# Adding a table's high and low sums on TensorE, with three pieces a table instead of four

**Profiler page.** The page is one execution under the profiler, slowest core; times in us unless marked ns, Lnnn a source line. Parts: engine busy times, 40 slices in busy tenths (PEclk is TensorE's granted clock), DMA queues, the critical chain, the costliest instruction groups (busy, mean ns, idle before and its releaser), DMA issues.

```text
span 471.5 us, 11708 instructions; the slowest of 8 cores (467.3 to 471.5 us)
## 1 busy us (share of the span) xinstructions
PE 410.0 (87%) x4468; PEld 309.4 (66%) x4468; DVE 425.4 (90%) x630; ACT 419.8 (89%) x495; POOL 322.0 (68%) x176
## 2 busy tenths in 40 slices
PE   1886699889997979998898988899898999899997
PEld 1553466567765658775677656676566877667785
DVE  6799499999999999999999999999999999999332
ACT  3886979999999999999999999999999999997134
POOL 7007677767787888888857877888798766786000
PEclk9997979999999979999999999999998999999999
DMA  7796556665766766656856677567677674616000
GB/s 196 234 301 205 167 134 173 201 211 158 219 169 160 203 180 189 210 162 161 233 151 204 176 206 213 168 186 186 156 210 177 202 211 144 178 15 193 2 1 1
DMA packets 40788, 80.70 MB, mean 171 GB/s; under 512 B 28302, under 2 KB 28431, under 8 KB 40604
## 3 DMA queue, kind: packets, MB, share of 16 engines
q1 hardware_dynamic: 21276, 74.69, 49.5%
q0 software_dynamic: 19456, 5.25, 11.4%
HBM read 79.56 MB, written 0.36 MB: 170 GB/s over the span
## 4 chain that ended last, share of the span: by engine, by line
DVE 28%; ACT 24%; PE 24%; issue 20%; DMA 3%; SPq 0%; DVEq 0%; ACTq 0%
PE ps L592 15%; ACT absolute L757 10%; DVE parts L987 9%; ACT counts L748 9%; DVE onehot_p L937 5%; DVE onehot_c L945 5%; DVE parts L978 3%; PE ps L578 3%; DMA raw_first<-counted 3%; ACT parts L764 2%; PE ps L639 2%; PE ps L660 2%; DVE newest L999 2%; DVE feats L431 1%; ACT staging L806 1%
## 5 line engine op out<-in xcount | busy, mean ns | idle before, releaser
L526 POOL DMA_INDIRECT rows<-table,look x160 | 313.4, 1959 | 108.7 <-issue 67.2
L592 PE MATMUL ps<-counts,parts 128*128 128x256 fp8e3 x2156 | 286.5, 281 | 0.0
L748 ACT CAST counts<-ps 128x990 int32<-128x990 f32 (+1 forms) x198 | 220.2, 1146 | 13.5 <-PE ps L578 9.5
L592 PEld LDWEIGHTS ps<-counts,parts 128*128 128x128 f16 x2156 | 197.3, 98 | 50.6 <-issue 0.3
L578 PE MATMUL ps<-onehot_c,onehot_p 60*128 60x99 bf16 x1892 | 81.1, 212 | 28.6 <-ACT counts L748 17.4
L578 PEld LDWEIGHTS ps<-onehot_c,onehot_p 60*128 60x128 bf16 x1892 | 50.7, 97 | 64.5 <-ACT counts L748 34.2
L987 DVE SCALAR_TENSOR_TENSOR parts<-raw_first,coef,parts 128x1792 f16<-128x1792 f32 (+1 forms) x44 | 81.4, 1851 | 2.0 <-ACT parts L764 1.6
L987 DVE SCALAR_TENSOR_TENSOR parts<-raw_last,coef,parts 128x1792 f16<-128x1792 f32 (+1 forms) x44 | 81.3, 1850 | 1.5 <-ACT parts L764 1.1
L937 DVE TENSOR_TENSOR onehot_p<-iota_by_lane,place 128x1280 bf16<-128x1280 bf16 (+1 forms) x110 | 80.9, 736 | 0.7
L757 ACT ACTIVATE absolute<-raw_first 128x1792 bf16<-128x1792 f32 (+1 forms) x43 | 65.1, 1515 | 7.8 <-DMA raw_first<-counted 7.6
L945 DVE TENSOR_TENSOR onehot_c<-column_c,weighted_s 128x990 bf16<-128x990 bf16 (+1 forms) x110 | 66.4, 604 | 0.0
(11 more groups left out here) (62 smaller groups left out, 188.8 us busy)
## 6 DMA issues: line engine op xcount, KB each, us to landing
raw_first<-counted SPq DMA_DIRECT2D x33, 896.0 KB
raw_last<-counted SPq DMA_DIRECT2D x33, 896.0 KB
raw_first<-counted SPq DMA_DIRECT2D x11, 448.0 KB
raw_last<-counted SPq DMA_DIRECT2D x11, 448.0 KB
rows<-table,look POOLq DMA_INDIRECT x160
wt<-w_top SPq DMA_DIRECT2D x1, 1536.0 KB, 8.1
bottom_cols<-bottom_rest SPq DMA_DIRECT2D x1, 579.5 KB
wt<-w_top SPq DMA_DIRECT2D x1, 512.0 KB, 9.7
```

The costliest lines, as they stand in the source:

```text
L526: nc.gpsimd.indirect_dma_start(rows[:, n % RING, l % SUMS, :], None, tables[n // TILES], bass.IndirectOffsetOnAxis(ap=look[:, n, l:l + 1]. ...
L592: mm = nc.tensor.matmul(acc[t % 2][:, 0:B], parts[:, j, :], count_bytes[t % 2][:, j % COLS, 0:B, j // COLS], start=(j == 0), stop=(j == SP ...
L748: nc.scalar.copy(counts[t % 2][:, :, u * UG * GS:(u * UG + g) * GS].rearrange("p c (g h s) -> p h g c s", h=HALVES, s=HS), unit_ps[n % 2][ ...
```

**Starting point.**

| | value |
|---|---|
| time, median of 3 runs | 471.63 us (471.51 to 471.76) |
| the profiled execution | 473.05 us, span of its slowest core 471.5 us |
| spans of the 8 cores | 467.3 to 471.5 us |
| busy share of the span | TensorE 87%, VectorE 90%, ScalarE 89%, GpSimd 68% |
| chain of waits that ended last | VectorE 28%, ScalarE 24%, TensorE 24%, issue 20%, DMA 3% |
| DMA | 80.70 MB, mean 171 GB/s |

**Task.**

```python
x = mlp(dense_x, bot)                              # 13 -> 512 -> 256 -> 64, relu
pooled = vmap(lambda tab, ix: take(tab, ix, axis=0).sum(axis=1))(tables, indices)   # 26 x 2048 x 64
Tcat = concatenate([x[:, None, :], transpose(pooled, (1, 0, 2))], axis=1)          # 27 vectors a sample
Z = einsum('bim,bjm->bij', Tcat, Tcat)
R = concatenate([x, Z[:, li, lj]], axis=1)         # the pairs below the diagonal: 64 + 351 values
return mlp(R, top)                                 # 415 -> 512 -> 256 -> 1, relu, sigmoid at the end
```

**Patch.** The accumulator is scaled and taken out whole (128 x 256) by ScalarE. TensorE adds the high and low halves with two constant matrices of ones and zeros, one for each half of the samples, so that the sum of each half lands in the partitions where it is placed, and VectorE places both halves with one multiplication by a mask. GpSimd builds the constants at the start. A table is split into pieces of 35, 35 and 28 rows instead of 28, 28, 28 and 14, and the slots of the bounds, the high and low steps, the placing and the gathered sums move. At the end, the order of TensorE's work is changed: half of the early products of the top network now stand behind the last pairwise products, and the last two chunks of the first top layer are no longer split into two halves of the samples. Left out below are the new semaphores and waits on them that follow from the names.

```diff
@@ -38,7 +38,7 @@
 LANES = 2
 UG = 5
 FIELDS = 3
-PIECES = (28, 28, 28, 14)
+PIECES = (35, 35, 28)
 HI_ON_ACT = (2,)
 
 SUMS = 4
...
@@ -255,9 +257,12 @@
         bound = sb(ctx, "bound", [P, C, NP + 2])
         top = sb(ctx, "top", [P, C, 2])
         coef = sb(ctx, "coef", [P, C, 2])
-        lo_part = sb(ctx, "lo_part", [D, B])
-
-        y = lo_part[0:1, :]
+        scaled = sb(ctx, "scaled", [P, B])
+
+        adding = sb(ctx, "adding", [P, TILES, P])
+        own_tile = sb(ctx, "own_tile", [P, TILES, 1])
+
+        y = scaled[0:1, :]
 
 
         feats = sb(ctx, "feats", [P, CHUNKS, B])
...
@@ -306,7 +311,7 @@
         gram_bank, last_banks = 6, [[4, 5], [6, 7]]
         LAST_STAGES = [FCH - 1, FCH - 2] if FCH % 2 else [FCH - 2, FCH - 1]
 
-        max_ps, bag_ps = banks[7][:, 0:P], banks[7][0:D, B:B + P]
+        max_ps, bag_ps, pooled_ps = banks[7][:, 0:P], banks[7][0:D, B:B + P], banks[7][:, B + P:B + 2 * P]
 
         bot_loads = [(dense_cols[:, :], dense_w_bot0), (bottom_cols[:, :], bottom_rest)]
         top_loads = [(wt0[:, :, :], w_top0), (wt1[:, :, :], w_top1)]
...
@@ -328,38 +333,40 @@
         summed_slot = [-(-FIRST_ROW[q + 1] // ROWS_PER_UNIT) - 1 for q in range(NP)]
 
 
-        hi_slot = {3: 0, 6: 1, 8: 2, UNITS: 3}
-        lo_slot = {4: 0, 7: 1, UNITS: 2, UNITS + 1: 3}
-        second_hi_slot = {4: 0, 6: 1, 8: 2}
-        second_lo_slot = {5: 0, 7: 1}
+        hi_slot = {4: 0, 7: 1, UNITS: 2}
+        lo_slot = {5: 0, 8: 1, UNITS + 1: 2}
         assert all(slot > summed_slot[q] for slot, q in hi_slot.items()) and len(hi_slot) == len(lo_slot) == NP
         HI_BEFORE, LO_BEFORE = sum(s < UNITS for s in hi_slot), sum(s < UNITS for s in lo_slot)
 
         ONEHOT_LEAD = 3
         FIRST_PAIRS = (ONEHOT_LEAD + 1) // 2
 
-        abs_slot = {0: 0, 2: 1, 4: 2, 6: 3}
+        abs_slot = {2: 0, 4: 1, 6: 2}
         MAX_PIECE, MAX_TABLES = 1, 2
-        head_abs_after = {3: 2, 4: 3}
+        head_abs_after = {4: 2}
         HEAD_SPREAD_AFTER = 5
-        first_abs_slot = {0: (1, 2), 1: (1, 3), 3: (2, 0), 6: (2, 1), 7: (2, 2), 8: (2, 3)}
+        first_abs_slot = {0: (1, 2), 3: (2, 0), 5: (2, 1), 7: (2, 2)}
         DENSE_PERIOD, DENSE_SLOT = 2, 5
 
-        ROWMAX_SLOT, SPREAD_SLOT, TOP_SLOT, EXP_SLOT, SCALE_SLOT = 8, UNITS, UNITS + 1, UNITS + 1, UNITS + 2
-
-        early_slot = {ROWMAX_SLOT: 2, SPREAD_SLOT: 3, TOP_SLOT: 4, EXP_SLOT: 4, SCALE_SLOT: 4}
+        ROWMAX, SPREAD, TOP, EXP, SCALE = BOUND_STEPS = range(5)
+        second_table, third_table = (2, 4, 4, 4, 4), (9, 10, 11, 11, 11)
+        later_table = (8, 10, 11, 11, 12)
+
+        def bound_slot(step, table):
+
+            own = (second_table, third_table)[table - 1] if table < 3 else later_table
+            return UNITS * max(0, table - 2) + own[step]
+
+        bound_at = {(step, bound_slot(step, table)): table for step in BOUND_STEPS for table in range(1, C)}
+        assert len(bound_at) == len(BOUND_STEPS) * (C - 1)
 
         def bound_table(step, t, u):
-
-            if t == 0 and u == early_slot[step]:
-                return 1
-            table = t + 2 if u == step else t + 1 if t > 0 and u + UNITS == step else C
-            return table if table < C else None
-
-
-        LO_TAKE_SLOT, POOL_SLOT = 1, 4
-
-        BAG_TURN_SLOT, BAG_SLOT_SLOT = 5, 7
+            return bound_at.get((step, UNITS * t + u))
+
+
+        TAKE_SLOT, ADD_SLOT, POOL_SLOT = 1, 4, 5
+
+        BAG_TURN_SLOT, BAG_SLOT_SLOT = 7, 8
 
         SET_SLOT = 8
         assert len(abs_slot) == NP
...
@@ -456,10 +463,8 @@
                 sp.wait_ge(chunk_loaded[0][0], 16)
                 sp.dma_start(idx[:, EARLY_TABLES * PG:], count_idx).then_inc(idx_in, 16)
                 load_chunk(0, 2)
-                sp.wait_ge(chunk_loaded[0][1], 16)
-                load_chunk(0, 3)
                 for q in range(NP):
-                    sp.wait_ge(chunk_loaded[q // 2][2 + q if q < 2 else q - 2], 16)
+                    sp.wait_ge(chunk_loaded[q // 2][(q + 1) % NP], 16)
                     load_chunk(1, q)
                 sp.dma_start(look[:, :, :], look_idx).then_inc(look_in, 16)
                 sp.dma_start(top_cols[:, :], top_small).then_inc(top_in, 16)
...
@@ -552,6 +557,18 @@
                                         base=0, pattern=[[-1, P]], channel_multiplier=1).then_inc(consts_ready, 1)
 
                 pool.wait_ge(consts_ready, CONSTS)
+                nc.gpsimd.memset(adding[:, :, :], 0.0).then_inc(adding_ready, 1)
+                nc.gpsimd.memset(own_tile[:, :, :], 0.0).then_inc(adding_ready, 1)
+                pool.wait_ge(adding_ready, 2)
+                for h in range(TILES):
+                    nc.gpsimd.memset(own_tile[h * D:(h + 1) * D, h, :], 1.0).then_inc(adding_ready, 1)
+                    pool.wait_ge(adding_ready, 3 + 3 * h)
+                    own = adding[:, h, h * D:(h + 1) * D]
+                    for part in range(2):
+                        nc.gpsimd.affine_select(out=own, in_=own, compare_op=ALU.not_equal, fill=1.0,
+                                                base=-D * part, pattern=[[-1, D]],
+                                                channel_multiplier=1).then_inc(adding_ready, 1)
+                        pool.wait_ge(adding_ready, 4 + 3 * h + part)
                 nc.gpsimd.memset(slots[:, :, :], 0.0).then_inc(slots_zeroed, 1)
                 for h in range(TILES):
                     pool.wait_ge(slots_zeroed, 1 + h)
...
@@ -586,7 +603,7 @@
                 def sum_rows(t, j):
                     q = max(q for q in range(NP) if FIRST_ROW[q] <= j)
                     if j == 0 and t >= 2:
-                        pe.wait_ge(pooled_done, TILES * (t - 1))
+                        pe.wait_ge(acc_taken, t - 1)
                     if j == FIRST_ROW[q]:
                         pe.wait_ge(lo_done, NP * t + q + 1)
                     mm = nc.tensor.matmul(acc[t % 2][:, 0:B], parts[:, j, :],
...
@@ -602,16 +619,33 @@
 
                     if bags_before(t - 1) > 0:
                         pe.wait_ge(bag_slotted, bags_before(t - 1))
+                    if t > 2:
+                        pe.wait_ge(pooled_done, t - 2)
                     mm = nc.tensor.matmul(max_ps, bound[:, t, NP + 1:NP + 2].to_broadcast([P, P]), ident[:, :],
                                           start=True, stop=True)
                     if t > 0:
                         mm._wait_ge(scale_ready, t)
                     mm.then_inc(max_spread, 1)
 
+                def add_parts(t):
+                    if t == 0:
+                        pe.wait_ge(adding_ready, 2 + 3 * TILES)
+                    pe.wait_ge(acc_taken, t + 1)
+                    pe.wait_ge(top_step, min(t + 3, C))
+                    if t > 0:
+                        pe.wait_ge(pooled_done, t)
+                    if bags_before(t + 1) > 0:
+                        pe.wait_ge(bag_slotted, bags_before(t + 1))
+                    for h in range(TILES):
+                        last = nc.tensor.matmul(pooled_ps, adding[:, h, :], scaled[:, h * P:(h + 1) * P],
+                                                start=(h == 0), stop=(h == TILES - 1))
+                    last.then_inc(parts_added, 1)
+
                 def turn_bag(n):
                     pe.wait_ge(bag_summed, n + 1)
 
                     pe.wait_ge(scale_ready, min(PERIOD_OF[n] + 2, C))
+                    pe.wait_ge(pooled_done, PERIOD_OF[n])
                     if n > 0:
                         pe.wait_ge(bag_slotted, n)
                     nc.tensor.transpose(bag_ps, bags[:, n % RING, :],
...
@@ -660,17 +694,11 @@
                     nc.tensor.matmul(banks[m][:, 0:B], wt0[own, k, m * P:(m + 1) * P], feats[own, k, :],
                                      start=(k == 0), stop=False)
 
-                def first_top_end(m, half):
-
-                    def own(columns):
-                        return columns.rearrange("p (z a y) -> p a z y", a=2, y=OCTETS // 2)[:, half]
-
+                def first_top_end(m):
                     for k in (CHUNKS - 2, CHUNKS - 1):
-                        last = nc.tensor.matmul(own(banks[m][:, 0:B]), wt0[:, k, m * P:(m + 1) * P],
-                                                own(feats[:, k, :]), start=False,
-                                                stop=(half == 1 and k == CHUNKS - 1))
-                    if half == 1:
-                        last.then_inc(top_mm, 1)
+                        last = nc.tensor.matmul(banks[m][:, 0:B], wt0[:, k, m * P:(m + 1) * P], feats[:, k, :],
+                                                start=False, stop=(k == CHUNKS - 1))
+                    last.then_inc(top_mm, 1)
 
                 def bottom(i):
                     m, terms = bot_steps[i]
...
@@ -697,9 +725,11 @@
                     for u in range(UNITS):
                         if t + 1 < C:
                             count_unit(t + 1, u)
-                        table = bound_table(SPREAD_SLOT, t, u)
```

(73 more changed lines are left out.)

**Outcome.** Change in run time: +6.5%.

The changed kernel takes 502.73 us (median of 4 runs, 501.89 to 503.04) against 471.69 us for the kernel before on the same chip: 1.0653 times as long, with a 95% interval of 1.0635 to 1.0671. It is 31 us slower. The profiled execution of the changed kernel has spans of 499.2 to 501.5 us on its eight cores, so no single core is to blame.

The account below looks back on a forecast made before the run. The prediction took ScalarE and VectorE, with TensorE nearly full, to bound the loop, and ScalarE's saving to set the gain of 4 to 6 us: 471.6 - 5 = 466.5 us, between 461.5 and 471.0, chance of faster 0.78.

Parts of the forecast that it names:

- the 1 us allowed for the head: In the head of the kernel: larger first pieces would cost perhaps 1 us.
- The step that missed: VectorE in the loop: cheaper placing and one low and one high step fewer save 0.5 to 0.7 us a table.
- ScalarE as the bound of the gain: ScalarE, fullest in the loop, saves 0.2 to 0.3 us a table; over 20 tables this sets the gain, 4 to 6 us.
- The single placing: VectorE in the loop: one placing of an estimated 0.6 us replaces two of 445 ns, 0.89 us together.
- The low steps: VectorE in the loop: three pieces save one low step a table; an instruction costs about 0.24 us apart from its rows.
- The two float32 products that add the sums: TensorE in the loop: four more matmul passes a table, 0.5 to 0.6 us, within 1.8 us of room.
- Moving the spread of the row maximum a slot behind: TensorE in the loop: should free most of 10.5 us of idle time, 0.6 us a table.
- The tail: End of the kernel, TensorE busy 24.2 of 27.5 us: new order removes no product, adds one, counted as nothing.
- The strongest rival that was named: In-order TensorE's new product waits for ScalarE's take, delaying counts: 0.3 us a table net, 473 us; chance of slower 0.14.

**Why the prediction was wrong.**

The forecast was 466.5 us, 5 us faster; the kernel took 502.73 us, 31 us slower. (471.6 - 5 is 466.6, and the 1 us allowed for the head is not in the sum; neither matters beside 36 us.)

**The main cause: two odd pieces cost VectorE its double rate.** The step that missed is the one that priced VectorE: it took the cost of rows from pieces of 28 and 14 rows and counted three pieces as one low and one high step saved, 0.5 to 0.7 us less a table with the cheaper placing. It priced the high step by its row count alone. The high step multiplies one float32 tensor in SBUF by a scale; a piece of 28 rows took 1161 ns before, and a piece of 35 rows takes 2542 ns, where the even pieces would give about 1.4 us (an estimate from 1161 ns for 28 rows and 678 ns for 14). Two such steps a table and 22 tables make 44 x 1.1 us, some 48 us of work on the engine that was already busy 98% of the loop. Measured on the page, the high step grew by 45.7 us; the low step and the placing gave back 10.7 us, and VectorE's busy time rose by 35.9 us. The spans differ by 30.0 us. That the odd count is the cause was shown three ways. With pieces of 36 and 34 rows in place of 35 and 35 the step took 1.4 to 1.5 us and the kernel 473.1 us. With the 35-row pieces kept, but walked in two halves of the columns, it took 1.45 us and the kernel 468.6 and 474.3 us in two runs. And the kernel before, with pieces of 27, 27, 27 and 17 rows and nothing else changed, took 517.7 us.

In the built program the input of that step is one unbroken run of 2240 elements, while its output is 35 runs of 64 with gaps, since the low halves lie between them. Counted outermost, that is 2240 (even) against 35 (odd). The Trainium skill, page "VectorE: DVE Perf Modes", section "Mode 2×_2P — use both read ports for one tensor", states that a one-input operation from SBUF to SBUF gives two results a cycle by splitting its access pattern in two halves along the outermost dimension, and that this needs that dimension to be "even (or odd and equal for src and dst)". This case's traces agree: 1.04 ns an element where the output counts 27 or 17 and the input an even run, 0.54 ns where both are even. By that sentence the same 35 rows would keep the double rate if both sides counted 35; no run here shows it.

**ScalarE as the bound of the gain: the step failed with the first.** The forecast let ScalarE, the fullest engine, set the size of the gain. In the changed kernel it never came to that: ScalarE's busy time from 100 to 420 us fell from 314.9 to 287.4 us because it waited, 31.7 us of it for counts that TensorE could not make as VectorE's one-hot matrices came late (TensorE idled 27.9 us for them in that stretch). Its saving itself was real: 419.8 to 412.7 us of busy time, 0.3 us for each of 22 tables, against 0.2 to 0.3 forecast. With the double rate back it was larger: ScalarE is busy 408.7 us with pieces of 36 and 34 rows, some 0.5 us a table less than before. The forecast had this term too small by about half, and no run shows why it depends on the pace.

**The gathers, which the forecast did not weigh at all.** Even without the odd pieces the forecast gain would not have come. With pieces of 36 and 34 rows the kernel took 1.0043 times the kernel before. GpSimd's 160 gathers run one behind the other, about 2.2 us each with 0.3 us between them. In the kernel before, GpSimd held them back 31.7 us between 100 and 420 us, and 38.6 us in the whole span, because it issues them in step with ScalarE's counts; that wait was all their slack. With even pieces it shrank to 6.5 and 11.7 us, and VectorE waited 8.7 to 18.3 us a core for gathered rows. Most of the slack went into the gathers themselves: the same 160 took 341.2 us instead of 313.4, and on every core they took longer than on any core of the kernel before. With 12 of 20 rows gathered, the even pieces took 457.7 us and the kernel before 471.3 us: what is left of the change is worth 13.6 us, nearly three times the forecast 5 us, and the gathers take all of it. So the size of the gain was also wrong, in both directions at once: too small for the engines that were counted, and too large once the gathers are counted.

**What held.** The single placing takes 0.63 us against a forecast of 0.6 (two of 445 ns before). The low steps gave 4.8 us in all. The two float32 products that add the sums take 0.71 us of TensorE from start to end, a little over the forecast 0.5 to 0.6. Moving the spread of the row maximum a slot behind took TensorE's wait for it from 10.5 to 2.6 us between 100 and 420 us, and to nothing with pieces of 36 and 34 rows. A part of that came back elsewhere: the transposes of the gathered sums, which TensorE did before without waiting, now stand behind VectorE's placing, and TensorE idled 8.2 us ahead of them in that stretch (4.9 us with pieces of 36 and 34 rows). The tail, from ScalarE's take of the last table to the end, is 26.7 us against 27.2 us: the new order of TensorE's work changes it by half a microsecond, as good as the forecast nothing. The strongest rival that was named, TensorE stuck behind ScalarE's take, does not show: between 100 and 420 us TensorE has no idle time ahead of the new products.

**What to carry to other kernels.**

When a one-input VectorE step between SBUF tensors changes shape, look at the outermost count of both its input and its output before pricing it from another shape: an input that lies in one run and an output with gaps count differently, and an odd count of rows in the output can double the step's time. Two shapes of one operation share a price only if they run at the same rate, so a slope read from two even pieces says nothing of an odd one. And before a gain is credited, look at each engine that is paced by the others: a wait for the pace (31.7 us here from 100 to 420 us) is all the slack it has. It is used up as the loop gets faster, and also where its own work gets longer beside another engine's instructions, as the gathers did here.

**What the runs showed of the hardware.**

The double rate hangs on one row: 27 rows took 2003 ns and 28 rows 1161 ns, 35 rows 2541 ns and 36 rows 1467 ns, each pair on kernels that differ in their pieces alone.

A gather on GpSimd does not have one length. While VectorE stood idle at the end of the loop, each took 1.55 us. From 100 to 420 us the mean was 1965 ns in the kernel before, 1888 ns in the changed kernel, 2176 ns with even pieces, 2096 ns with even pieces and 12 rows, and 1773 ns in the kernel before with odd pieces. What makes them longer can be read from their starting times. The changed kernel, whose high step runs at the single rate (core 4):

```profile
362.27 2.54 DVE L1008 TENSOR_SCALAR parts<-raw_first,coef 128x2240 f16<-128x2240 f32 x1
363.08 1.56 POOL L531 DMA_INDIRECT rows<-table,look  x1 [1.29 <-ACT counts L778]
364.85 2.55 DVE L1017 SCALAR_TENSOR_TENSOR parts<-raw_first,coef,parts 128x2240 f16<-128x2240 f32 x1
364.95 3.88 POOL L531 DMA_INDIRECT rows<-table,look  x1 [0.30 <-issue]
```

Both steps last 2.5 us. The gather that began within the high step, which reads one tensor, took 1.56 us. The one that began within the low step, which reads two tensors in SBUF, had 2.45 us of that step ahead of it and took 3.88 us, 1.43 us beyond its end. So it goes throughout: on that core 48 gathers began within a high step of 35 rows and took 0.94 to 1.57 us, however much of the step was left; 37 began within a low step of 35 rows and took 2.78 us in the mean, each 0.8 to 1.5 us more than what was left of the step. A high step at the double rate holds them too: with the same 35 rows walked in halves, the gather that began at 62.01 us, 1.29 us before the end of such a step, took 2.70 us. The other way the traces show little: the 31 low steps of 35 rows that began while a gather ran took 2.54 to 2.56 us.

The Trainium skill, page "SBUF — State Buffer", section "SBUF: two separate sides", states that VectorE and GpSimd share a pair of SBUF ports as an exclusive lock, taken for a whole instruction by a VectorE operation in a two-port mode, or by one with two SBUF inputs against a GpSimd operation that reads SBUF. This case's traces agree in both cases, with the lengths above. So a double-rate step that is good for VectorE can cost GpSimd time: with nothing but the walk of the high step changed, the 160 gathers took 339.1 us instead of 307.0. How much of a gather's mean length each of the two kinds of steps adds stays open.
